# A graph layer on one core: remaining float32 products made from halves, one ring of gathered rows, written-out stages

## The diff under test

- Products with `wq`, `w1`, `w2` and `w_root` are made from halves too: three fp32r products instead of one in float32. The weights are split once (`wq`, `w1` in the front, `w2` at the start of mix, `w_root` in `rest_phase`). The transposed rows are split in the front and stored in HBM as halves (`xs_dram`, twice the bytes of `xT_dram`); mix and gnn load them for each group through GpSimd's queue, gnn a group ahead. After the first norm and after the ReLU, ScalarE writes each tile twice (full and fp32r) and VectorE subtracts the low half.
- One class `Edges` holds one ring, one set of one-hot tiles and one set of semaphores for both stages. The first four steps are gathered in the front. Mix does 7 steps a group, gnn 10 a group in its first 11 groups; one-hot operands are float16.
- The hardware loops are written out; indices are read in place and not staged.
- `bo` and `ln1_b + b2` enter as an fp32r product of two rows in front of the sums in PSUM, so two VectorE additions of 125x512 for each pair of subtiles fall away. `ln2_g` and `ln2_b` are applied in gnn ("base").

```diff
-ACC = max(N + W, NPAD)
+ACC = N + W
-SGI = 8
-MIX_SG = SGI * (GROUPS + 2)
+MIX_E = 7
+GNN_E = 10
+GNN_EARLY = 7
+MIX_SG = MIX_E * (GROUPS + 2)
...
+class Edges:
...
+    def gather(self, pool, t):
+
+        if t >= RING:
+            pool.wait_ge(self.summed, t + 1 - RING)
+        for c in range(CPS):
+            pool.indirect_dma_start(
+                out=self.ring[:, t % RING, c, :], out_offset=None, in_=self.table[:, :],
+                in_offset=bass.IndirectOffsetOnAxis(ap=self.src_t[:, t * CPS + c:t * CPS + c + 1], axis=0),
+            ).then_inc(self.gathered[t % RING], 16)
...
 def mix_order(ns, first=False, last=False):
-    plan = """t0 E ln20 t1 ln21 w10 q0 w11 E norm20 norm21 qphi0 q1 w12 E qphi1 den0 w13 out0 w14 E den1 divide0 w15 E
-              divide1 w16 w17 E residual0 residual1 out1 wo0 wo1 wo_sum0 wo_sum1 ln10 w20 E ln11 norm10 norm11 w21 w2_sum0
-              w22 E w23 w2_sum1"""
+    plan = """t0 t1 q0 E q1 E ln20 tlow0 ln21 tlow1 w10 norm20 norm21 qphi0 w11 E wlow0 qphi1 w12 wlow1 den0 w13 wlow2 den1
+              w14 E wlow3 divide0 w15 wlow4 w16 divide1 wlow5 w17 wlow6 residual0 wlow7 residual1 wo0 wo1 wo_sum0 wo_sum1
+              ln10 ln11 w20 E norm10 norm11 w21 E w2_sum0 w22 E w23 w2_sum1"""
...
 # mix, GpSimd
+            load_split(0)
+            load_split(1)
+            for t in range(RING, MIX_SG + RING):
+                edges.gather(pool, t)
+                g, s = divmod(t - RING, MIX_E)
+                if s == 1 and 1 <= g < GROUPS:
+
+                    load_split(g + 1)
...
 # mix, ScalarE
-                        nc.scalar.activation(ffh[:, s, 0:n], psF[:, bank, 0:n], ACT.Relu,
-                                             bias=colb[:, B1 + s:B1 + s + 1]).then_inc(f_saved, 1)
+                nc.scalar.activation(fh[:, s % 2, 0:n], psF[:, pos % F, 0:n], ACT.Relu, bias=colb[:, B1 + s:B1 + s + 1])
+                nc.scalar.activation(ff_s[:, 0, s, 0:n], psF[:, pos % F, 0:n], ACT.Relu, bias=colb[:, B1 + s:B1 + s + 1]
+                                     ).then_inc(f_saved, 1)
...
 # mix, VectorE
-                step(nc.vector.tensor_tensor(pair(ya, s), pair(ya, s), row(R_BO), ALU.add))
...
+                    elif what == "wlow":
+                        dve.wait_ge(f_saved, position("w1", g, s) + 1)
+                        nc.vector.tensor_tensor(ff_s[:, 1, s, 0:n], fh[:, s % 2, 0:n], ff_s[:, 0, s, 0:n].bitcast(F32), ALU.subtract
+                                                ).then_inc(ff_low, 1)
...
 # mix, TensorE
-                            last = nc.tensor.matmul(psF[:, bank, 0:n], w1[:, k, s * P:(s + 1) * P], x1T[:, k, 0:n],
-                                                    start=(k == 0), stop=(k == K2 - 1))
+                            for wp, xp in PARTS:
+                                last = nc.tensor.matmul(psF[:, pos % F, 0:n], w1[:, wp, k, s * P:(s + 1) * P], x1_s[:, xp, k, 0:n],
+                                                        start=(k == 0 and (wp, xp) == PARTS[0]),
+                                                        stop=(k == K2 - 1 and (wp, xp) == PARTS[-1]))
...
-                        for k in range(FF // P):
-                            last = nc.tensor.matmul(psN[0:SUB, p, s % 2, :], ffh[:, k, s * SUB:(s + 1) * SUB],
-                                                    w2[:, k, :], start=(k == 0), stop=(k == FF // P - 1))
+                        nc.tensor.matmul(psN[0:SUB, p, s % 2, :], ones[0:2, :], bias_s[0:2, 1, :], start=True, stop=False)
+                        for k in range(FT):
+                            for fp, wp in PARTS:
+                                last = nc.tensor.matmul(psN[0:SUB, p, s % 2, :], ff_s[:, fp, k, s * SUB:(s + 1) * SUB],
+                                                        w2[:, wp, k, :], start=False, stop=(k == FT - 1 and (fp, wp) == PARTS[-1]))
...
 # gnn, the order of a group
-    EDGE_PLACES = ((0, 0), (0, 1), (0, 2), (1, 0), (1, 2), (2, 0), (2, 1), (2, 2))
+    AFTER_GATE = (0, 2, 3, 5, 6, 8, 9)
...
+                out = out + [("root", m) for m in range(HM)]
+                if with_edges:
+                    out = out + [("edges", edge)]
                 for m in range(HM):
-                    out = out + [("h", m), ("h_split", m)]
+                    out = out + [("rel", m), ("h_split", m)]
...
 # gnn, TensorE
-                pe.wait_ge(xT_in, g * 16 + 16)
-                for k in range(K2):
-                    nc.tensor.matmul(psF[:, m % F, 0:GN], w_root[:, k, m * P:(m + 1) * P], xT[:, k, :], start=(k == 0), stop=False)
+                    pe.wait_ge(xs_in, g * 16)
...
                 for k in range(K2):
                     for wp, xp in PARTS:
+                        nc.tensor.matmul(psF[:, m % F, 0:n], w_root[:, wp, k, m * P:(m + 1) * P], xs[:, xp, k, 0:n],
+                                         start=(k == 0 and (wp, xp) == PARTS[0]), stop=False)
```

More of the change, by code:

```diff
@@ L163, in gps_layer @@
             colb = sb(mixw, "colb", [P, 14])
[L164 to L169, removed]
+            front_phase(nc, io, sb, psum, sem, edges, accT, ident, src_t, dst_rel, base_i, flag_i, iota_w, qdiv, kvwo, wq, w1, colb)
@@ L267, in row_tiles @@
             return dram[b * T * P:(b + 1) * T * P, :].rearrange("(j p) d -> p j d", p=P)
+        splits = ((wq, wq_raw), (w1, w1_raw))
         @block.sync
@@ L280, in _ @@
             sp.dma_start(wo[:], io["mix_wo"]).then_inc(w_in, 16)
-            load(2)
             sp.dma_start(src_t[:], io["src"]).then_inc(edges_in, 16)
             sp.dma_start(closed[:], io["closed"]).then_inc(edges_in, 16)
[L284 to L297, removed]
+            sp.dma_start(colb[:], io["mix_cols"]).then_inc(mix_w_in, 16)
+            for t in range(TILES):
+                if (t + 1) % T == 0:
+                    b = t // T
+                    sp.wait_ge(xn_ready, t + 1)
+                    if b + 2 < B:
+                        load(b + 2)
+                    sp.dma_start(row_tiles(io["xn_dram"], b), xnb[:, b % 2, :, 0:D]).then_inc(xn_out[b % 2], 16)
+                    sp.wait_ge(low_ready, t + 1)
+                    sp.dma_start(row_tiles(io["table_dram"], b), xhl[:, b % 2, :, :, :].rearrange("p j t d -> p j (t d)")
+                                 ).then_inc(table_out[b % 2], 16)
+                if (t + 1) % C == 0 or t + 1 == TILES:
+                    c = t // C
+                    cut = slice(c * C * P, (t + 1) * P)
+                    sp.wait_ge(lowT_ready, t + 1)
+                    sp.dma_start(io["xs_dram"][:, :, :, cut], xsb[:, c % 2, :, :, 0:cut.stop - cut.start].bitcast(F32)
+                                 ).then_inc(xs_out[c % 2], 16)
             sp.wait_ge(rest_ready, 1)
@@ L382, in _ @@
                     normalize(s)
-                if s + T < TILES:
-                    stats(s + T)
+                for j in ((), (), (), (0, 1), (2, 3), (4, 5), (6,))[s % T]:
+                    t = (s // T + 1) * T + j
+                    if t < TILES:
+                        stats(t)
                 if 2 <= s < TILES + 2:
@@ L449, in exponentials @@
                 nc.scalar.activation(rk[:, t % 2, :], kb[:, t % 2, :], ACT.Relu).then_inc(ek_ready, 1)
+            for n, (w, raw) in enumerate(splits):
+                act.wait_ge(raw_in[n], 16)
+                nc.scalar.copy(w[:, 0, :, :].rearrange("p k d -> p (k d)"), raw).then_inc(raw_high, 1)
             for s in range(TILES + 2):
@@ L516, in _, with __init__, one_hot, sum_rows @@
             last.then_inc(kvwo_ps, 1)
+class Edges:
+    def __init__(self, nc, io, ctx, sb, sem, accT, src_t, dst_rel, base_i, iota_w):
+        self.nc, self.table, self.accT = nc, io["table_dram"], accT
+        self.src_t, self.dst_rel, self.base_i, self.iota_w = src_t, dst_rel, base_i, iota_w
+        self.ring = sb(ctx, "ring", [P, RING, CPS, 2 * D], F16)
+        self.oh = sb(ctx, "oh", [P, OH, CPS, W], F16)
+        self.gathered = [sem(ctx, f"gathered{r}") for r in range(RING)]
+        self.hot_ready = sem(ctx, "hot_ready")
+        self.summed = sem(ctx, "summed")
+        self.added = sem(ctx, "added")
+    def gather(self, pool, t):
[6 more added lines that the diff above has]
+            ).then_inc(self.gathered[t % RING], 16)
+    def one_hot(self, dve, t):
+        if t >= NSG:
+            return
+        if t >= OH:
+            dve.wait_ge(self.summed, t + 1 - OH)
+        self.nc.vector.tensor_tensor(
+            self.oh[:, t % OH, :, :],
+            self.dst_rel[:, t * CPS:(t + 1) * CPS].rearrange("p (c o) -> p c o", o=1).to_broadcast([P, CPS, W]),
+            self.iota_w[:].rearrange("p (o w) -> p o w", o=1).to_broadcast([P, CPS, W]), ALU.is_equal).then_inc(self.hot_ready, 1)
+    def sum_rows(self, pe, psG, t):
+        pe.wait_ge(self.hot_ready, t + 1)
+        if t >= 2:
+            pe.wait_ge(self.added, t - 1)
+        pe.wait_ge(self.gathered[t % RING], (t // RING + 1) * (16 * CPS))
+        for k in range(K2):
+            for c in range(CPS):
```

(172 more changed lines are left out.)

930 lines of the change are left out of this document (410 added, 520 removed).

## What the kernel has to compute

```python
xn = _layernorm(x)
# mix: attention, first norm, feed-forward 256 -> 1024 -> 256, second norm
q = xn @ Wq + bq
out = (phi(q) @ kv * z) @ Wo + bo
y = _layernorm(xn + out, ln1_g, ln1_b)
ff = relu(y @ W1 + b1) @ W2 + b2
s1 = _layernorm(y + ff, ln2_g, ln2_b)
# gnn: sum of neighbours, hidden layer 256 -> 512, gates 512 -> 3 * 512, output
agg = segment_sum(xn[src], dst, N)
h = relu(agg @ W_rel + b_rel + xn @ W_root)
i, f, g, o = split(h @ W_ih.T + b_ih + b_hh)
h_lstm = sigmoid(o) * tanh(sigmoid(i) * tanh(g))
x = x + h_lstm @ W_fc + b_fc + s1
# then the experts on _layernorm(x), added to x
```

## Baseline

| what | value |
|---|---|
| median of three runs | 1871.78 us (1869.13 to 1876.97) |
| the profiled execution | 1881.77 us, span 1880.0 us |
| TensorE (PE) busy | 1658.5 us, 88% |
| VectorE (DVE) busy | 1076.0 us, 57% |
| GpSimd (POOL) busy | 1048.1 us, 56% |
| ScalarE (ACT) busy | 621.4 us, 33% |

### Profiler output for the unedited kernel

The page is one execution under the profiler, slowest core; times in us unless marked ns, Lnnn a source line. Parts: engine busy times, 40 slices in busy tenths (PEclk is TensorE's granted clock), DMA queues, the critical chain, the costliest instruction groups (busy, mean ns, idle before and its releaser), DMA issues. The chain is left out here.

```text
span 1880.0 us, 31832 instructions
## 1 busy us (share of the span) xinstructions
PE 1658.5 (88%) x9842; PEld 1251.0 (67%) x9842; DVE 1076.0 (57%) x2749; ACT 621.4 (33%) x1131; POOL 1048.1 (56%) x1062
## 2 busy tenths in 40 slices
PE   5883699999999999469999999999999974999996
PEld 4771466666666666347777777787777763888885
DVE  7764466666666666333343443343443343899998
ACT  3540233333333333132322222322223223544453
POOL 3234777777776777355665555655556302566553
PEclk9996799999999999779999999999999996999998
DMA  6653334444444433352443333433334202011111
GB/s 211 234 177 115 112 110 117 119 119 122 119 120 116 124 116 106 99 182 82 122 122 108 93 109 99 133 111 103 102 100 116 83 28 78 22 44 44 48 47 47
DMA packets 113531, 200.11 MB, mean 106 GB/s; under 512 B 15594, under 2 KB 82000, under 8 KB 113232
## 3 DMA queue, kind: packets, MB, share of 16 engines
q0 software_dynamic: 39936, 109.11, 20.4%
q1 hardware_dynamic: 73551, 90.47, 14.8%
HBM read 160.62 MB, written 38.89 MB: 106 GB/s over the span
## 5 line engine op out<-in xcount | busy, mean ns | idle before, releaser
L1291 POOL DMA_INDIRECT g_ring<-table_dram,g_stage x384 | 384.1, 1000 | 283.8 <-PE psG L1520 165.6
L665 POOL DMA_INDIRECT ring<-table_dram,stage x448 | 438.8, 980 | 166.1 <-issue 126.0
L1560 PE MATMUL psF<-h_split,w_ih 128*128 128x500 f32 (+1 forms) x1872 | 437.4, 386 | 2.0 <-DVE h_split L1403 2.0
L1560 PEld LDWEIGHTS psF<-h_split,w_ih 128*128 128x128 f32 x1872 | 334.2, 188 | 62.1 <-DVE h_split L1403 2.5
L1783 POOL TENSOR_TENSOR hg_split<-hg,hg_split 128x500 fp32r<-128x500 f32 (+1 forms) x104 | 145.2, 1406 | 124.4 <-ACT hg_split L1811 113.2
L1018 PE MATMUL psF<-x1T,w 128*128 128x500 f32 (+1 forms) x416 | 188.5, 587 | 14.8 <-ACT x1T L732 14.8
L1030 PE MATMUL psN<-w,ffh 128*125 128x256 f32 x800 | 184.2, 386 | 14.0 <-DVE ya L840 14.0
L1030 PEld LDWEIGHTS psN<-w,ffh 128*125 128x125 f32 x800 | 148.9, 190 | 39.3 <-issue 18.1
L1896 PE MATMUL psF<-z_split,e 128*128 128x500 f32 (+1 forms) x624 | 149.3, 385 | 15.9 <-DVE z_split L1826 15.9
L1907 PE MATMUL psN<-e,hg_split 128*125 128x512 f32 x400 | 145.4, 401 | 5.3 <-POOL hg_split L1783 4.1
L1386 DVE TENSOR_TENSOR accT<-accT,psG 128x80 f32 x96 | 22.9, 239 | 213.6 <-PE psG L1520 193.2
(11 more groups left out here) (190 smaller groups left out, 2647.0 us busy)
## 6 DMA issues: line engine op xcount, KB each, us to landing
ring<-table_dram,stage POOLq DMA_INDIRECT x448
xin<-in_x SPq DMA_DIRECT2D x7, 896.0 KB, 6.0
xn_dram<-xnb SPq DMA_DIRECT2D x7, 896.0 KB, 7.7
table_dram<-xhl SPq DMA_DIRECT2D x7, 896.0 KB, 8.2
xT_dram<-xnT SPq DMA_DIRECT2D x7, 896.0 KB, 10.0
g_ring<-table_dram,g_stage POOLq DMA_INDIRECT x384
xng<-xn_dram SPq DMA_DIRECT2D x12, 500.0 KB
s_dram<-yb SPq DMA_DIRECT2D x12, 500.0 KB
```

What stands on the lines that cost most here:

```text
L665: pool.indirect_dma_start(out=ring[:, r, c, :], out_offset=None, in_=io["table_dram"][:, :], in_offset=bass.IndirectOffsetOnAxis(ap=stage[ ...
L1291: pool.indirect_dma_start(out=ring[:, r, c, :], out_offset=None, in_=io["table_dram"][:, :], in_offset=bass.IndirectOffsetOnAxis(ap=stage[ ...
L1560: last = nc.tensor.matmul(psF[:, pos % F, 0:n], w_ih[:, wp, k, x * DH + m * P:x * DH + (m + 1) * P], h_s[:, xp, k, 0:n], start=(k == 0 and ...
```

## Forecast, written ahead of the run

TensorE was taken to bound both mix and gnn; 45 us off in mix, 30 in gnn and 12 at the start summed to 87 us off. The forecast was 1785 us, 1735 to 1850 for 8 in 10.

## On the chip

Run time went up by 7.2%.

The changed kernel takes 2011.56 us (median of four runs, 2009.11 to 2014.48) against 1871.41 us before: a ratio of 1.0723, 95% interval 1.0700 to 1.0746. It is 140 us slower, where 87 us less was forecast.

The account below looks back on a forecast made before the run.

Parts of the forecast that it names:

- Which engine bounds: Mix and gnn: TensorE bounds both, 93 of 100 us busy in mix and 99 in gnn, at full clock.
- 45 us of the gain for mix: Mix: near 5.5 us off a 44.5 us period in each of 12.5 groups, counted as 45 us in all.
- ten low halves against eight removed passes: Mix, VectorE: ten subtractions for eight removed passes, two reciprocals of 3.3 us among them; can hold the w1 stretch back.
- The step that failed: Mix: the 1.18 us stall before the first w1 product is covered by query products put there, in each group.
- The prices of the products: TensorE: an fp32r product takes 0.243 us over 500 columns, 0.122 over 250; three take 0.73 and 0.37.
- The eight bias rows: Mix: eight bias rows cost 1.0 us in each group.
- The forecast of 30: Gnn: root products save 16 us and the 34.7 us input wait goes; 30 of the 50 kept because of GpSimd.
- GpSimd at the limit of gnn: Gnn: ten steps and a load are some 51 us in a group of about 52, so GpSimd becomes nearly the limit.
- The start: Start of mix: four steps already gathered, worth up to 20 us; front's splitting and storing costs about 8: 12 us gained.
- The rival: Gnn groups stretch to 57 us, low halves serialise w1, mix gains nothing, front's cost remains: 1895 us; slower had chance 0.09.

## Afterwards

### Why the prediction was wrong

The main cause: in mix, the passes that ScalarE and VectorE need for the halves of the feed-forward stood, in the list of steps, ahead of two results that TensorE waits for. TensorE stopped for 3.0 and 3.9 us in every group, and behind each stop its clock ran at half rate. Mix, with the passage to gnn, became 107.7 us longer (654.3 to 762.0) of the 131.7 by which the two profiled executions differ: TensorE stood idle 62.5 us longer there, and was busy 45.3 us longer with products that are cheaper at full clock. With only the feed-forward back in float32 mix took 646.6 us and the kernel 1893.61; with the same instructions in another order mix took 663.3 us and the kernel 1912.44.

- **Which engine bounds.** The prediction took TensorE to bound mix after the change as before, weighed VectorE's ten low halves against eight removed passes by count, and kept 45 us of the gain for mix. By count it was near: VectorE was busy for 403.8 us of mix before and 408.0 after (ScalarE for 199.0 and 277.8). What it did not follow is the place of the passes in the lists. Some of the removed ones had stood ahead of the attention's sum, for which TensorE waited 1.27 us in a group before and not at all after; the new ones came between TensorE and its next input in two other places.
- **The step that failed** is the one that let the 1.18 us stall before the first w1 product be covered by the query products put there, and so counted 45 us off in mix. The transposed rows now take four passes of ScalarE for each pair of subtiles (two before) and a subtraction on VectorE that stands among the steps of the second norm, so this stall rose to 3.0 us in spite of the query products. The wait for the attention's divisions, which a group did not have before and the sum had no term for, came to 3.9 us. The wait between the two transposes went from 0.9 to 2.1 us.
- **What the sum left out**: the clock. In windows of mix it was 0.98 to 1.00 before and 0.83 to 0.87 after. With idle products of w1 and w2 put into the two waits it was 0.98 to 1.00 again, mix 65.8 us shorter and the kernel at 1945.52 us, with no wait taken away: the w1 products took 156.4 us and not 190.8, the attention output 62.4 and not 102.7. The Trainium skill, "TensorE: Matmul & The Clock Gate", section "HAM oscillation — how this bites in real kernels", describes a matmul kernel whose clock falls anew in each tile because TensorE waits in each; this trace agrees (0.50 behind the waits of 3.0 and 3.9 us in every group), with waits on other engines in the place of DMA.
- **What was right, and a term that was not.** The prices of the products: at full clock 0.24 us for 500 columns and 0.13 for 256, against 0.243 and 0.122 taken from the trace before. The eight bias rows of a mix group were put at 1.0 us, a figure without a row; at full clock each holds TensorE for 0.31 us, 2.5 in all, so by the same sum the cheaper products of a group were worth about 3 us and not 4.6. No run shows mix without waits, so what they save in time there stays open.
- **Gnn**, with root products in halves, two more edge steps a group and no such waits, became 19.0 us shorter at a clock of 1.00. The forecast of 30 had counted the wait before the first root product too, 34.7 us, as gained. That is a single wait, over the loading and splitting of gnn's weights, and it grew to 41.7 us: with it gnn gained 12 us and not 30.
- **GpSimd at the limit of gnn** was feared, with 51 us of work in a group of about 52, and is not seen: a gnn group took 57.0 us before and 56.3 after. GpSimd issues some 73 gathers of 1.25 us in 100 us, 91 us, which is near; but TensorE is busy for 99.3 us or more of every such window between 1000 and 1600 us.
- **The start** was to gain 12 us and lost 45.6. The four steps gathered early held up GpSimd's reduction and the first load of mix; with them put back behind that load the first query product came 17.1 us sooner and the kernel took 1993.46 us. That the front itself would be 18 us longer was put at 8; which part of its added work costs that was not tried.
- **The rival** in the prediction (GpSimd stretches gnn, low halves serialise w1, mix gains nothing, 1895 us) was half right: low halves did come between TensorE and w1, but gnn was not stretched, and mix did not merely gain nothing. It lost 107.7 us, for the rival too had no term for the clock, nor for the wait on the divisions.

### What to carry to other kernels

Before counting what cheaper products save, follow the list of steps from each product back to the pass that releases it: a pass that is new on that way can cost its length in every group, whatever its engine's share of busy time. In this kernel waits of 3.0 and 3.9 us in every group of a stage had a second price in the clock behind them, so read the granted clock in windows of a few us, and move the late pass forward or work into the wait. A transfer that is sent early can still be late for the kernel, when it stands in one engine's queue before what the next stage waits for.

### What the runs showed of the hardware

After waits of 3.0 and 3.9 us the granted clock went to 0.50 and stayed there for about six and ten us with TensorE at work, in every full group of mix from 300 us on. The length of the wait alone doesn't tell: behind the wait of 2.1 us between the two transposes the clock stayed at 1.00 in all eleven full groups of the kernel after the change, and in the kernel with filled waits it fell behind the same wait in four groups of ten, in one from 1.00 at 588 to 590 us to 0.50 at 592 to 594, and was back at 1.00 from 596 on. Behind waits of 1.2 us, with the feed-forward in float32, the windows of mix show 1.00; in the kernel before, with waits of 0.9 and 1.2 us, one group fell too (0.60 and 0.55 from 484 to 488 us).

Three fp32r products in the place of one in float32 are cheaper at 256 columns too, though each loads its weights anew (24 loads stand beside 24 products): 24 of them took 3.12 us, 0.39 for each product, where 32 float32 passes, 16 products, took 7.15, 0.45 for each.
